# GpSimd issues the transfers that pad the keys, and the padded blocks lie in another order

### Which function is being tuned?

```python
# one attention layer, for each sequence b
q = (xq @ Wq + bq)                       # 128 x 256, 16 heads of 16
k, v = split(xkv @ Wkv + bkv)
attn = softmax(q_h @ k_h.T / sqrt(16))   # for each head h
x = x + (concat(attn @ v_h) @ Wp + bp)
# after the third layer
x = x + g_ff * (gelu(xm @ fc1_w + fc1_b) @ fc2_w + fc2_b)
```

### What was edited?

SP keeps the two transfers for q, and GpSimd issues the two for k, between `input_base` and `norm_step` of its slot. In `qp` and `kp` the blocks of the even heads now lie at 0 and 1 and those of the odd heads at 2 and 3 (before: 0 and 2, 1 and 3), so that each partition of a transfer is one piece of 1 KB in place of two of 512 B at its destination. The exponentials and the attention go over the blocks in the new order.

```diff
             def pad_q(slot, n, l):
...
-                sp.dma_start(dst[:, 0:C4:2, :].bitcast(F32), src[:, :, :]).then_inc(q_padded[l], 16)
-                sp.dma_start(dst[0:P - HD, 1:C4:2, :].bitcast(F32), src[HD:P, :, :]).then_inc(q_padded[l], 16)
-
-            def pad_k(slot, n, l):
-                sp.wait_ge(k_copied[l], n + 1)
-                after(sp, st_done[l], n)
-                dst, src = kp[l], k32[slot % 2]
-                sp.dma_start(dst[:, 0:C4:2, :].bitcast(F32), src[:, :, :]).then_inc(k_padded[l], 16)
-                sp.dma_start(dst[0:P - HD, 1:C4:2, :].bitcast(F32), src[HD:P, :, :]).then_inc(k_padded[l], 16)
+                sp.dma_start(dst[:, 0:KT, :].bitcast(F32), src[:, :, :]).then_inc(q_padded[l], 16)
+                sp.dma_start(dst[0:P - HD, KT:C4, :].bitcast(F32), src[HD:P, :, :]).then_inc(q_padded[l], 16)
...
                     pad_q(slot, *task_b(slot))
-                    pad_k(slot, *task_b(slot))
...
+            def pad_k(slot, n, l):
+                pool.wait_ge(k_copied[l], n + 1)
+                after(pool, st_done[l], n)
+                dst, src = kp[l], k32[slot % 2]
+                nc.gpsimd.dma_start(dst[:, 0:KT, :].bitcast(F32), src[:, :, :]).then_inc(k_padded[l], 16)
+                nc.gpsimd.dma_start(dst[0:P - HD, KT:C4, :].bitcast(F32), src[HD:P, :, :]).then_inc(k_padded[l], 16)
...
                     input_base(task_i(slot))
+                if task_b(slot):
+                    pad_k(slot, *task_b(slot))
                 if task_a(slot):
                     norm_step(slot, *task_a(slot))
...
-                for t, done in ((0, exp_a_done), (1, exp_b_done)):
-                    nc.scalar.activation(prob[:, :, 2 * t:2 * t + 2, :], x_of[:, :, 2 * t:2 * t + 2, :], ACT.Exp,
+                for e, done in ((0, exp_a_done), (1, exp_b_done)):
+                    nc.scalar.activation(prob[:, :, 2 * e:2 * e + 2, :], x_of[:, :, 2 * e:2 * e + 2, :], ACT.Exp,
...
-                for t, done in ((0, exp_a_done), (1, exp_b_done)):
+                for e, done in ((0, exp_a_done), (1, exp_b_done)):
                     pe.wait_ge(done[l], n + 1)
-                    for e in range(2):
+                    for t in range(KT):
...
-                                                       prob[:, g, 2 * t + e, :], start=True, stop=True)
+                                                       prob[:, g, 2 * e + t, :], start=True, stop=True)
```

### What does the profiler show before the change?

One profiled execution on the slowest core, in us unless ns is written; L12 is line 12 of the kernel. 1 busy time (PEld: TensorE's weight loads), 2 busy tenths in 40 slices (PEclk: granted clock), 3 DMA queues, 4 the chain that ended last, 5 costly groups with the idle time before them and its releaser, 6 DMA issues.

```text
span 2028.9 us, 61464 instructions
## 1 busy us (share of the span) xinstructions
PE 1885.1 (93%) x23882; PEld 1613.2 (80%) x23882; DVE 1473.9 (73%) x2584; ACT 1292.7 (64%) x2751; POOL 570.2 (28%) x973
## 2 busy tenths in 40 slices
PE   4589999999999999999999999999999999999986
PEld 3467888888888888888888888888888888888865
DVE  1357777777777777778777777777777777777652
ACT  0246666676666666677666766676667666666643
POOL 0123233323223223232333333323332323223210
PEclk9789999999999999999999999999999999999978
DMA  6233333333333333333333333333333333332210
GB/s 202 76 91 100 90 103 103 97 99 107 98 90 103 97 90 104 108 100 95 104 103 100 99 104 100 101 101 105 98 100 103 106 98 97 98 108 83 77 42 24
DMA packets 282750, 198.04 MB, mean 98 GB/s; under 512 B 49888, under 2 KB 266144, under 8 KB 282336
## 3 DMA queue, kind: packets, MB, share of 16 engines
q1 hardware_dynamic: 270176, 168.92, 29.9%
q0 software_dynamic: 12288, 25.19, 3.4%
HBM read 61.10 MB, written 11.80 MB: 36 GB/s over the span
## 4 chain that ended last, share of the span: by engine, by line
PE 86%; DMA 5%; issue 4%; DVE 2%; ACT 1%; SPq 1%; POOL 0%; ACTq 0%; DVEq 0%; POOLq 0%
PE ps_y L742 19%; PE ps_y L822 12%; PE ps_y L832 11%; PE ps_x L769 10%; PE ps_y L806 9%; PE ps_y L757 7%; PE ps_y L750 7%; PE ps_x L727 6%; DMA qp<-q 3%; PE ps_y L793 2%; PE ps_y L779 1%; DVE nm L593 1%; PE ps_x L688 1%; SPq L327 1%; PE ps_y L787 1%
## 5 line engine op out<-in xcount | busy, mean ns | idle before, releaser
L593 DVE TENSOR_REDUCE nm<-ps_x 128x16 f32<-128x2048 f32 x192 | 440.2, 2293 | 131.9 <-PE ps_x L727 131.1
L499 ACT ACTIVATE prob<-ps_x 128x1024 f32<-128x1024 f32 x384 | 372.5, 1022 | 208.2 <-PE ps_x L769 208.2
L585 DVE RECIPROCAL rsum<-o_sum 128x256 f32<-128x256 f32 x192 | 334.6, 1743 | 19.7 <-DMA o_sum<-att 19.7
L431 POOL DMA_DIRECT2D o_sum<-att x192 | 111.0, 578 | 735.3 <-ACT o_sum L509 711.6
L491 ACT ACTIVATE q<-ps_y,cols 128x128 f32<-128x128 f32 x384 | 120.4, 365 | 278.9 <-PE ps_y L742 278.9
L822 PE MATMUL ps_y<-mlpT,w_fc 128*128 128x128 f32 x2048 | 264.6, 284 | 0.9 <-ACT mlpT L452 0.9
L822 PEld LDWEIGHTS ps_y<-mlpT,w_fc 128*128 128x128 f32 x2048 | 247.2, 198 | 9.3 <-ACT mlpT L452 1.3
L769 PEld LDWEIGHTS ps_x<-qp,kp 17*128 17x128 f32 x6144 | 194.2, 191 | 73.9 <-issue 73.8
L832 PE MATMUL ps_y<-w_fc,hT 128*128 128x256 f32 x1024 | 248.0, 386 | 1.9 <-ACT hT L517 1.5
L769 PE MATMUL ps_x<-qp,kp 17*128 17x128 f32 x6144 | 231.2, 288 | 9.9 <-DMA qp<-max_scratch 5.9
L742 PE MATMUL ps_y<-xT,w_q 128*128 128x128 f32 x1536 | 230.1, 295 | 3.2 <-ACT cT L452 2.3
(11 more groups left out here) (78 smaller groups left out, 2821.6 us busy)
## 6 DMA issues: line engine op xcount, KB each, us to landing
gate<-gates_scratch SPq DMA_DIRECT2D x64, 512.0 KB, 3.8
qp<-q SPq DMA_DIRECT2D x192, 128.0 KB, 2.3
kp<-k SPq DMA_DIRECT2D x192, 128.0 KB, 2.3
o_sum<-att POOLq DMA_DIRECT2D x384, 64.0 KB, 2.3
qp<-q SPq DMA_DIRECT2D x192, 112.0 KB, 2.4
kp<-k SPq DMA_DIRECT2D x192, 112.0 KB, 2.4
x_in<-in_x SPq DMA_DIRECT2D x64, 128.0 KB, 2.2
c_in<-in_ctx SPq DMA_DIRECT2D x64, 128.0 KB, 2.4
```

The costliest lines, as they stand in the source:

```text
L499: nc.scalar.activation(prob[:, :, 2 * t:2 * t + 2, :], x_of[:, :, 2 * t:2 * t + 2, :], ACT.Exp, scale=SCALE).then_inc(done[l], 1)
L585: nc.vector.reciprocal(flat(rsum[:, :, :]), o_and_sum[:, 1, :]).then_inc(sum_inverted[l], 1)
L593: nc.vector.tensor_reduce(nm[slot % 2][:, 0:H].rearrange("p (c g) -> p g c", g=G), x_of, AX.X, ALU.max, negate=True).then_inc(max_done[l], 1)
```

### How long did it take before?

| what | value |
|---|---|
| time, median of 3 runs | 2034.54 us (2021.0 to 2037.22) |
| profiled execution, its own time | 2031.06 us |
| span of the profiled execution | 2028.9 us |
| TensorE (PE) busy | 1885.1 us, 93% |
| VectorE (DVE) busy | 1473.9 us, 73% |
| ScalarE (ACT) busy | 1292.7 us, 64% |
| GpSimd (POOL) busy | 570.2 us, 28% |
| hardware queue q1: packets, share of 16 DMA engines | 270176, 29.9% |
| software queue q0: packets, share | 12288, 3.4% |

### What was expected?

TensorE was taken to bound the kernel. Its 0.76 us wait for keys less 0.15 us of hold-up gave about 0.6 us a sequence, 38 us, cut to 28 us for longer issues: 2006 us, range 1985 to 2036 us.

### Did it help?

| | before | after |
|---|---|---|
| time, median | 2030.36 us (4 runs, 2021.0 to 2037.22) | 2009.67 us (4 runs, 2007.92 to 2010.69) |
| profiled execution, its own time | 2031.06 us | 2009.4 us |
| span | 2028.9 us | 2007.6 us |
| TensorE busy | 1885.1 us | 1881.9 us |
| GpSimd busy | 570.2 us | 783.8 us |

The account below looks back on a forecast made before the run.

Parts of the forecast that it names:

- the 1 KB pieces, which were given nothing: Padded q and k transfers: larger pieces relieve DMA engines that nothing else waits for, so 0 us of gain.
- the price of the keys' place in SP's queue: TensorE's 0.76 us wait ahead of the first scores: keys fourth in SP's queue; moving them to GpSimd removes it.
- The hold-up of the inverse deviation: GpSimd's key issues ahead of the inverse deviation: layer norm, transposes and attention slip by some 0.15 us a sequence.
- The allowance for the number of partitions: GpSimd's key issues: 128 or 112 partitions against 64 measured, so 0.65 to 0.7 us an issue; gain kept about 28 us.
- the slower case that the prediction named: GpSimd's issue grows with partitions to 1.15 us, holding up the inverse deviation: 2069 us; slower by over 1% had chance 0.14.
- the 28 us that the sum kept: Whole kernel: predicted net gain, from about 0.6 us a sequence or 38 us, reduced for somewhat longer GpSimd issues.
- The two allowances: GpSimd's issues: 0.15 us a sequence of inverse-deviation delay, and 0.65 to 0.7 us an issue, lowering 38 us to 28 us.
- the two outcomes held likeliest: Whole kernel time: faster by over 1%, chance 0.60, and within 1%, chance 0.26.

### Why the prediction came out near the time, and where it was wrong

The kernel was predicted at 2006 us, 28 us below the 2034.54 us then known, and took 2009.67 us, 20.7 us below the 2030.36 us of before; the ratio is 0.990 (0.9855 to 0.9946). The total held, in part by luck; the parts that made it up did not. In what follows a slot is one of three steps of work for each of the 64 sequences, the scores are TensorE's products of the padded queries and keys, and the transposes are those of the layer norm's rows, which wait for GpSimd's inverse deviation.

**The main cause of the measured gain is the 1 KB pieces, which were given nothing.** With the new block order alone, SP still issuing everything, the kernel took 2011.45 us (0.9916 of before), as good as the whole change. With GpSimd issuing the keys but the old order and 512 B pieces it took 2051.81 us (1.0118), slower than before. The prediction said that the pieces "relieve DMA engines that nothing else waits for". But TensorE waits for the landing of exactly these transfers in the short one of the three slots, which carries no half of the MLP, SP's issues come one behind the other, and GpSimd's issues stand in front of the layer norm. Going from 512 B to 1 KB, SP's first query issue went from a median of 0.66 to 0.52 us, and GpSimd's two key issues from 0.74 and 0.68 to 0.56 us each; with the keys on GpSimd the second query transfer landed after a median of 2.5 instead of 3.2 us. Where in the run the pieces alone gain is less clear: of the 15.7 us that they took from TensorE's wait ahead of the scores, 4.8 us lie between 300 and 1700 us, the stretch that the prediction read, and 10.9 us at the two ends. In that stretch the two waits together were 40.4 us before, 35.6 us with the pieces alone, 57.3 us with the move alone and 29.9 us with both; why the ends gain so much is not shown.

**That TensorE's idle time was a wait for the padded transfers was right; that all of it was the price of the keys' place in SP's queue was not.** In the slot that was read the wait of 0.76 us had no releaser in the profile ("issue"), but the last key transfer left at 999.97 and landed 2.6 us later, near 1002.57, and the scores began at 1002.66. The issues of that stretch before (996.5 to 1003 us), KB and us to landing, have it:

```profile
kp<-k SPq DMA_DIRECT2D x1, 112.0 KB, 2.6
```

With the keys on GpSimd and 512 B pieces this idle time without a releaser fell from 50.2 to 2.5 us. The prediction had the whole 0.76 us of the slot removed by the move. TensorE's idle time ahead of the scores fell by 43.1 us in the whole run, 0.67 us for each of 64 sequences; moving the keys with 512 B pieces removed 29.2 us of it, about two thirds, and the 1 KB pieces alone removed 15.7 us. After the change the queries' transfer ends the wait more often than the keys' (11 times against 3).

**The hold-up of the inverse deviation was foreseen and sized too small.** GpSimd's two issues stand ahead of its inverse deviation, and the delay was taken as 0.15 us a sequence. TensorE's wait for the normalised rows rose from 20.8 to 45.0 us, 24.2 us in all or 0.38 us a sequence. In the slot read after the change GpSimd began its first issue 0.30 us behind the keys, not at once, and reached the inverse deviation 0.39 us behind the variance; before, in the slot that the prediction read, it was 0.08 us behind (start at 999.39, variance done at 999.31):

```profile
999.15 0.16 DVE L624 TENSOR_TENSOR ve<-mv,eps_pow 128x1 f32<-128x1 f32 x1
```

With the queries, which are written first, on GpSimd in place of the keys this wait was 29.0 us, and the kernel took 1992.77 us (0.9824): so 16.0 of the 24.2 us that the change gave back went as soon as GpSimd's issues came earlier. With the 1 KB pieces already in place, moving the keys removed 27.4 us ahead of the scores (56.6 to 29.2) and cost 23.8 us at the transposes (21.2 to 45.0); the two times, 2011.45 and 2009.67 us, are not told apart by their intervals.

**The allowance for the number of partitions was unneeded as an allowance for longer issues, and stood on the wrong quantity.** It took some 10 us off the gain. It was 0.65 to 0.7 us an issue for 128 or 112 partitions, and the slower case that the prediction named had 1.15 us, twice the 0.577 us of 64 partitions. One 1 KB piece for each partition took 0.555 and 0.556 us, no more than the 0.577 us that 64 partitions took before. What lengthened the issue was two pieces to a partition: 0.738 us at 256 pieces and 0.681 us at 224. The mechanism of that slower case, GpSimd's issue holding up the inverse deviation, is what made the kernel with 512 B pieces slower. The page "DMA: Bandwidth & Descriptors" of the Trainium skill says, in its section "Anatomy of one DMA — SWDGE (gpsimd) path", that many descriptors can be emitted before their incremental cost shows up; the runs agree, with no growth from 64 to 128 pieces and 0.18 us more at 256.

**Why the total came near all the same.** The net gain of the two waits was 18.9 us in place of the 28 us that the sum kept, and TensorE's busy time added 3.2 us. Only 10.5 of the 18.9 us lie between 300 and 1700 us, where the scores' wait fell by 28.4 us and the transposes' rose by 17.9 us; the other 8.4 us come from the ends of the run, which the prediction had not read: it carried that stretch over to all 64 sequences. The two allowances, 0.15 us of hold-up and some 10 us for longer issues, make about 20 us of cost and so happen to lie near the 24.2 us that the hold-up took, though the issues were no longer; and the pieces, given nothing, made up for a part of the wait that the move alone would have left. That the forecast was within 4 us of the time is therefore luck in part, and the kernel with the move alone took 46 us more than the forecast. At 1.0% the gain lies on the border between the two outcomes held likeliest, faster by over 1% and within 1%, and its interval reaches into both.

### What carries over to other kernels?

Before a transfer is moved to an engine that computes, look at what that engine does next in its order and whose data comes first: with the earlier pair (the queries) on GpSimd the kernel took 1992.77 us, with the later one 2009.67 us. Count the pieces of each transfer on the path: here they changed both the issuer's time and the landing. When two parts are changed together, time each alone: here moving the keys alone made the kernel 1.18% slower, the new order of the blocks alone made it 0.84% faster, and the sum of the two would have had the wrong sign for the 1.0% that both together gained.

### What did the runs show that was not expected?

- GpSimd's issue did not follow the partitions: the median was 0.577 us for 64 pieces of 1 KB and 0.553 us for 128, but 0.740 us for 256 pieces of 512 B of the same 128 KB.
- With two engines issuing at once the landings came later. The second query transfer from SP took a median of 2.3 us to land when SP issued all four in 1 KB pieces, 2.5 us when GpSimd issued the keys beside it; with 512 B pieces it was 2.4 and 3.2 us. The Trainium skill has it in "DMA: Bandwidth & Descriptors", section "Issuing engines are not separate DMA queues", that transfers from different engines run on the same 16 DMA engines and interleave; the later landings agree. By that section only time on the issuer's sequencer is saved; here the last key transfer left 0.82 us earlier in the slots shown (1.67 us behind the keys before, 0.85 us after).
- What stays open is which part of a 512 B transfer's later landing lies in the DMA engines and which in the engine that generates it; no run here separates the two. Open too is what it would be worth to let GpSimd compute the inverse deviation ahead of its issues.
